# Two cross-attention layers on one core: Gram blocks with a quarter summed by ScalarE, and a rewritten stage between the layers

### Which function is being tuned?

```python
x = x + L0_xattn(layernorm(x), ctx, mask)       # x (16, 56, 256), ctx (16, 1500, 128)
x = x + L0_ffn(layernorm(x))                    # einsum('btd,rde->bte') / sqrt(8) + bias
x = x + L1_xattn(layernorm(x), ctx)
x = x + L1_ffn(layernorm(x))                    # 16 experts, top 4, and a shared one

def L0_xattn(h, c, mask):                       # 16 heads of 128, 8 key/value heads repeated
    attn = softmax(where(mask, (h @ Wq) @ (c @ Wk).T / sqrt(128), -inf))
    return (attn @ (c @ Wv)) @ Wo

def L1_xattn(h, c):                             # 16 heads, 16 key/value heads
    q, k = rmsnorm(h @ Wq, gq), rmsnorm(c @ Wk, gk)      # over the 128 of each head
    attn = softmax(q @ k.T / sqrt(128))
    return (attn @ (c @ Wv)) @ Wo
```

### What was edited?

First attention: each tile of 125 rows now has four blocks of two fp32r matmuls, 36 N and 12 A a batch, where before there were 42 N of two and 6 A of three matmuls. In an A block VectorE multiplies as in N, and ScalarE sums each head from SBUF. The fold of Wv and Wo moves into the last batch as side jobs V, with their loads. Between the layers, the work goes by halves of the tokens in the order of `MID`; the squares of all 16 heads are summed into 16 rows of one bank, one root and one reciprocal of 16 x 448 serve a half, and each head's row is spread with two fp32r matmuls; the reciprocal of `rk` is cut in 16. In the second attention the sums come out of two matmuls with ones on all partitions, and VectorE inverts 128 x 448 twice; `spread` is gone.

```diff
-NPROD, LAG_N, NLOW = 4, 2, 4
-BLOCKS = [(t, g) for t in range(NT) for g in range(DVE_G + t % 2)]
-SQUARED = [t for t in range(NT) if t % 2 == 0]
+NPROD, NPROD_ACT, LAG_N, NLOW = 5, 2, 3, 4
+NBLK = NT * DVE_G
-STEPS = ["MNMANM", "MNMNNM"] + ["NMNAMNM", "NMNNMNM"] * 2 + ["NNMANMN", "NNMNNMN", "NNMANMN", "NTNNTNN", "NANNNN", ""]
+STEPS = ["MNMNM", "MNAMNMN", "NMNAMNNM", "NMANMNM", "NMNAMNNM", "NMNAMNM", "ANMNNMN", "NNMANMN", "NAMNNMA", "NTANTNN", "ANNA", ""]
...
+            if b == B - 1 and 3 <= t < 3 + G0:
+                STEP_JOBS[b, t].append(add("V", b))
@@ first_attention
+            sp.wait_ge(s.ctx_lo, NLOW * B)
+            sp.dma_start(m.wvT[:, :, :], a.wvT0).then_inc(s.ld_wv, 16)
+            sp.wait_ge(s.pv, NT * (B - 1))
+            sp.wait_ge(s.side_pe, last_of(B - 2, "MTNA") + 1)
+            sp.dma_start(m.vo[:, :, :], a.wo0).then_inc(s.ld_wo, 16)
...
-                bank = side[n % 3]
                 for c in range(4):
-                    sq = bank[0:KT, 128 * c:128 * c + 128]
-                    last = act.activation(sq, sq, ACT.Square, accum_out=msq[:, t, 12 + c:13 + c])
-                last.then_inc(s.side_act, 1)
+                    whole = prod_act[at % NPROD_ACT][:, c, :]
+                    last = act.activation(whole, whole, ACT.Copy, accum_out=msq[:, t, 12 + c:13 + c])
+                last.then_inc(s.sum_act, 1)
...
+                    for c in range(2):
+                        last = pe.matmul(bank[:, D * c:D * c + D], m.wvT[:, i, :], m.vo[:, 2 * i + c, :], start=True, stop=True)
                 else:
-                    if kind == "A":
-                        pe.matmul(bank[0:KT, :], clo[b % 2][:, keys], m.norm_hi[:, cols], start=True, stop=False)
@@ second_attention
-                dve.reciprocal(m.inv[0:QBLK, :], norm_banks[0:QBLK, 0, 0:TT]).then_inc(s.inv, 1)
+                need(dve, s.o_done, 2 * b)
+                for half in range(2):
+                    dve.reciprocal(inv[:, half, :], norm_banks[:, half, 0:HALF]).then_inc(s.inv, 1)
...
-                for j in range(QBLK):
-                    last = pe.matmul(norm_banks[:, 0, 0:TT], m.row_of[0:KT, 127 - j:255 - j], acc[:, TT * j:TT * j + TT],
-                                     start=j == 0, stop=j == QBLK - 1)
+                for half in range(2):
+                    last = pe.matmul(norm_banks[:, half, 0:HALF], m.ones[0:KT, :], acc[:, HALF * half:HALF * half + HALF],
+                                     start=True, stop=True)
@@ between_layers (rewritten)
+MID = [("y", 0, 0), ("y", 0, 1), ("y", 1, 0), ("o", 0, 0), ("o", 0, 1), ("ya", 1, 1)]
+MID += [("t1", 0, 0), ("t1", 0, 1), ("f", 0, 0), ("f", 0, 1), ("y", 1, 1), ("t2", 0, 0), ("t2", 0, 1), ("o", 1, 0), ("o", 1, 1)]
+for h in range(H + 1):
+    MID += [("q", 0, h)] if h < H else []
+    MID += [("ms", 0, h - 1)] if h >= 1 else []
+    MID += [("t1", 1, 0), ("t1", 1, 1), ("f", 1, 0), ("f", 1, 1)] if h == 5 else []
+    MID += [("t2", 1, 0), ("t2", 1, 1)] if h == 10 else []
+for h in range(H + 6):
+    MID += [("q", 1, h)] if h < H else []
+    MID += [("ms", 1, h - 1)] if 1 <= h <= H else []
+    MID += [("r", 0, h - 5)] if 5 <= h < H + 5 else []
+    MID += [("k", 0, h - 6)] if h >= 6 else []
+for h in range(H + 1):
+    MID += [("r", 1, h)] if h < H else []
+    MID += [("k", 1, h - 1)] if h >= 1 else []
...
+                if kind == "ms":
+                    pe.matmul(bk[7][:, 0:HALF], m.row_of[:, 127 - i:255 - i], sq[i % 2][:, :], start=i == 0, stop=i == H - 1).then_inc(s.ms, 1)
...
+                elif kind == "r":
+                    one = ident_r[:, i:i + 1].to_broadcast([128, 128])
+                    pe.matmul(bank[:, 0:HALF], one, rlo[half][:, :], start=True, stop=False)
+                    last = pe.matmul(bank[:, 0:HALF], one, rhi[half][:, :], start=False, stop=True)
...
+                dve.reciprocal(rinv[half][:, :], std[half][:, :]).then_inc(s.rinv, 1)
...
+                    dve.scalar_tensor_tensor(qn[i % 2][:, :].rearrange("p (b q) -> p b q", q=QS), wide(bank), gain[:, 0:1],
+                                             qs_of(half, i), ALU.mult, ALU.mult).then_inc(s.on_dve, 1)
+                    if half == 0:
+                        dve.reciprocal(m.rk[:, i, :, :], m.rk[:, i, :, :]).then_inc(s.rk_inv, 1)
```

More of the change, by code:

```diff
@@ L311, in first_attention @@
         prod = [sb(f"prod{i}", [KT, 4, C], F32) for i in range(NPROD)]
+        prod_act = [sb(f"prod_act{i}", [KT, 4, C], F32) for i in range(NPROD_ACT)]
         msq = sb("msq", [KT, NT, H], F32)
@@ L432, in _ @@
                         if JOBS[n].kind == "A":
-                            norms(n)
+                            add_up(n)
+                        if JOBS[n].kind == "V":
+                            i = JOBS[n].i
+                            act.wait_ge(s.side_pe, n + 1)
+                            act.activation(m.vo[:, 2 * i:2 * i + 2, :], side[n % 3][:, :], ACT.Copy).then_inc(s.side_act, 1)
                 values_out(b)
@@ L696, in second_attention @@
         "ld_land", "ld_nat0", "ld_nat1", "ctx_hi", "ctx_lo", "q_hi", "q_lo", "scores", "scaled", "probs", "pv", "acc",
-        "den", "inv", "spread", "o_raw", "o_done"])
+        "den", "inv", "o_raw", "o_done"])
     LAG, NP = 2, 3
@@ L831, in normalise @@
                 o = m.qs[:, bass.ds(b, 1), :, :].rearrange("p o (a h) q -> p (o a) (h q)", a=2)
-                dve.wait_ge(s.spread, 2 * b + 2)
-                dve.tensor_tensor(o, norm_banks[:, :, 0:HALF], o, ALU.mult).then_inc(s.o_done, 1)
+                for half in range(2):
+                    dve.wait_ge(s.inv, 2 * b + half + 1)
+                    dve.tensor_tensor(o[:, half, :], inv[:, half, :], o[:, half, :], ALU.mult).then_inc(s.o_done, 1)
             def body(b, par, nxt, nxt2):
@@ L885, in sums @@
                 pe.wait_ge(s.acc, (NT - 1) * (b + 1))
-                need(pe, s.o_done, b)
-                for j in range(QBLK):
-                    last = pe.matmul(norm_banks[:, 0, 0:TT], m.row_of[0:KT, 127 - j:255 - j], acc[:, TT * j:TT * j + TT],
-                                     start=j == 0, stop=j == QBLK - 1)
+                need(pe, s.inv, 2 * b)
+                for half in range(2):
+                    last = pe.matmul(norm_banks[:, half, 0:HALF], m.ones[0:KT, :], acc[:, HALF * half:HALF * half + HALF],
+                                     start=True, stop=True)
                 last.then_inc(s.den, 1)
[L892 to L899, removed]
             def body(b, par, nxt, nxt2):
@@ L918, in _, with taken, layer_norm_half_vector, layer_norm_half_scalar @@
             sums(B - 1)
-            spread(B - 1)
+MID = [("y", 0, 0), ("y", 0, 1), ("y", 1, 0), ("o", 0, 0), ("o", 0, 1), ("ya", 1, 1)]
[13 more added lines that the diff above has]
+    MID += [("k", 1, h - 1)] if h >= 1 else []
+RING = [job for job in MID if job[0] not in ("ms", "ya")]
+NRING = 7
+TAKEN_BY = {"y": "act", "t1": "act", "t2": "act", "q": "act", "k": "act", "o": "dve", "f": "dve", "r": "dve"}
+def taken(job):
+    return sum(TAKEN_BY[j[0]] == TAKEN_BY[job[0]] for j in RING[:RING.index(job) + 1])
+def layer_norm_half_vector(dve, m, s, half):
+    tiles = range(4 * half, 4 * half + 4)
+    for j in tiles:
+        dve.bn_stats(m.stats[:, j, :], m.x[:, j, :]).then_inc(s.ln_stats, 1)
+    for j in tiles:
+        dve.wait_ge(s.ln_stats, j + 1)
+        dve.bn_aggr(m.meanvar[:, j, :], m.stats[:, j, :]).then_inc(s.ln_aggr, 1)
+    four = slice(4 * half, 4 * half + 4)
+    dve.wait_ge(s.ln_aggr, 4 * half + 4)
+    dve.tensor_scalar(m.vareps[:, four], m.meanvar[:, four, 1], LN_EPS, None, ALU.add).then_inc(s.ln_var, 1)
+    dve.wait_ge(s.ln_std, half + 1)
+    dve.reciprocal(m.rstd[:, four], m.std[:, four]).then_inc(s.ln_rstd, 1)
+    dve.wait_ge(s.ln_rstd, half + 1)
+    for j in tiles:
+        dve.tensor_scalar(m.xn[:, j, :], m.x[:, j, :], m.meanvar[:, j, 0:1], m.rstd[:, j:j + 1],
+                          ALU.subtract, ALU.mult).then_inc(s.xn, 1)
+def layer_norm_half_scalar(act, m, s, half):
+    four = slice(4 * half, 4 * half + 4)
+    act.wait_ge(s.ln_var, half + 1)
+    act.activation(m.std[:, four], m.vareps[:, four], ACT.Sqrt).then_inc(s.ln_std, 1)
 def between_layers(nc, m, a, tag, sem):
@@ L925, in between_layers @@
     s2 = semaphores(sem, tag + "2", LN_SEMAPHORES)
[L926 to L934, removed]
+    s = semaphores(sem, tag, ["ld_fac", "ld_bias", "ld_wq", "ld_wk", "ld_g", "ready", "on_act", "on_dve", "fac", "gain",
+                 "zero", "ident_r", "bias", "rk_std", "rk_inv", "sq", "ms", "std", "rinv", "r_hi", "r_lo", "qn"])
     with ExitStack() as ctx:
@@ L961, in _ @@
             sp.dma_start(fac[:, :, :, :], a.factors).then_inc(s.ld_fac, 16)
             sp.dma_start(bias[:, :], a.bias.to_broadcast([TT, D])).then_inc(s.ld_bias, 16)
+            sp.dma_start(gains[:, :], a.gains).then_inc(s.ld_g, 16)
             sp.dma_start(wq[:, :, :], a.wq1).then_inc(s.ld_wq, 16)
             sp.dma_start(wkT[:, :, :], a.wkT1).then_inc(s.ld_wk, 16)
```

(89 more changed lines are left out.)

275 lines of the change are left out of this document (114 added, 161 removed).

### Where does the old version spend its time?

The page is one execution under the profiler, slowest core; times in us unless marked ns, Lnnn a source line. Parts: engine busy times, 40 slices in busy tenths (PEclk is TensorE's granted clock), DMA queues, the critical chain, the costliest instruction groups (busy, mean ns, idle before and its releaser), DMA issues. The chain is left out here.

```text
span 2375.1 us, 27437 instructions
## 1 busy us (share of the span) xinstructions
PE 2218.0 (93%) x9314; PEld 1610.4 (68%) x9314; DVE 1570.5 (66%) x2570; ACT 827.6 (35%) x1751; POOL 1405.8 (59%) x1145
## 2 busy tenths in 40 slices
PE   8899999999999999999997598799999999976998
PEld 5477777777777777777774343477777777744887
DVE  2588888888888888888871689444444444404666
ACT  2233333333333333333331144334434344311332
POOL 0288887888777888877880000577777777602221
PEclk9799999999999999999998899899999999997999
DMA  2100000000000000000003000111011111010111
GB/s 86 52 21 20 27 27 14 26 13 27 27 27 14 27 14 27 27 27 14 1 1 150 0 0 0 66 52 53 27 52 46 33 52 33 7 69 14 40 46 36
DMA packets 14706, 76.79 MB, mean 32 GB/s; under 512 B 1698, under 2 KB 2178, under 8 KB 13218
## 3 DMA queue, kind: packets, MB, share of 16 engines
q1 hardware_dynamic: 14578, 75.18, 9.4%
HBM read 74.26 MB, written 0.92 MB: 32 GB/s over the span
## 5 line engine op out<-in xcount | busy, mean ns | idle before, releaser
L469 POOL TENSOR_TENSOR l_prod<-l_prod 125x256 f32<-125x256 f32 x672 | 483.9, 739 | 227.9 <-DVE l_prod L531 225.3
L531 DVE TENSOR_TENSOR l_prod<-l_side,l_xq 125x512 f32<-125x512 f32 x672 | 460.5, 685 | 92.7 <-PE l_side L661 87.0
L412 ACT ACTIVATE l_probs<-l_slots,mask_bias 125x448 f32<-125x448 f32 x384 | 240.8, 635 | 567.9 <-PE l_slots L603 567.7
L815 DVE TENSOR_TENSOR l_scaled<-l_slots,rk 125x896 f32<-125x896 f32 x192 | 209.6, 1091 | 308.8 <-PE l_slots L868 306.6
L795 POOL TENSOR_TENSOR l_acc<-l_acc,l_probs 125x896 f32<-125x896 f32 x160 | 337.5, 2109 | 116.6 <-ACT l_probs L757 114.1
L660 PE MATMUL l_side<-norm_lo,l_chi 128*125 128x512 f32 x768 | 379.5, 494 | 5.4 <-DVE l_prod L531 5.3
L612 PE MATMUL l_psO<-l_probs,l_nat 125*128 125x448 f32 x768 | 349.0, 538 | 0.0
L463 POOL TENSOR_TENSOR l_acc<-l_acc,l_probs 125x896 f32<-125x896 f32 x160 | 338.1, 2113 | 0.0
L879 PE MATMUL l_psO<-l_probs,l_nat 125*128 125x448 f32 x768 | 320.1, 539 | 2.1 <-ACT l_probs L757 2.1
L757 ACT ACTIVATE l_probs<-l_scaled 125x896 f32<-125x896 f32 x192 | 182.7, 952 | 348.5 <-DVE l_scaled L815 336.7
L661 PE MATMUL l_side<-norm_hi,l_chi 128*125 128x512 f32 x768 | 302.5, 394 | 0.0
(11 more groups left out here) (181 smaller groups left out, 3725.8 us busy)
## 6 DMA issues: line engine op xcount, KB each, us to landing
l_land<-in_ctxT SPq DMA_DIRECT2D x32, 750.0 KB, 4.3
l_nat<-in_ctxN SPq DMA_DIRECT2D x32, 750.0 KB
post_we<-in_experts SPq DMA_DIRECT2D x20, 384.0 KB, 3.1
pre_wqT<-in_wqT SPq DMA_DIRECT2D x1, 2048.0 KB, 7.3
mid_wo<-in_wo SPq DMA_DIRECT2D x1, 2048.0 KB, 10.7
mid_fac<-in_factors SPq DMA_DIRECT2D x1, 2048.0 KB, 15.3
mid_wq<-in_wq SPq DMA_DIRECT2D x1, 2048.0 KB, 20.2
post_wo<-in_wo SPq DMA_DIRECT2D x1, 2048.0 KB, 9.5
```

Source lines behind the costliest of these rows:

```text
L412: act.activation(P[t % NP][:, HALF * i:HALF * i + HALF], bank_of("S", t, i)[0:KT, 0:HALF], ACT.Exp, bias=m.mask_bias[:, b, t:t + 1]).then_ ...
L469: pool.tensor_tensor(buf[:, :, 0:C // 2], buf[:, :, 0:C // 2], buf[:, :, C // 2:C], ALU.add).then_inc(s.half_sum, 1)
L531: dve.tensor_tensor(prod[g % NPROD][:, :, :], bank, xt.unsqueeze(1).to_broadcast([KT, 4, C]), ALU.mult).then_inc(s.side_dve, 1)
L815: dve.tensor_tensor(scaled[t % 2][:, :].rearrange("p (a h q) -> p a h q", a=2, q=QS), src, rk.to_broadcast([KT, 2, H // 2, QS]), ALU.mult) ...
```

### What were the times without the change?

| | |
|---|---|
| median of 3 runs | 2378.61 us (2377.42 to 2379.19) |
| profiled execution | 2376.87 us, span 2375.1 us, mean granted TensorE clock 0.972 |
| busy over the span | PE 2218.0, DVE 1570.5, POOL 1405.8, ACT 827.6 us |
| 200 to 1180 us, first attention (980 us) | PE 975.0, DVE 837.4, POOL 797.8, ACT 363.6 us, clock 1.00 |
| 1254 to 1276 us, weights loaded and folded (22 us) | PE 9.5, DVE 5.0, ACT 4.4 us, clock 0.69; one wait of 12.6 us for the load of wo |
| 1276 to 1325 us, values through the folded weights (49 us) | PE 48.3 us, clock 1.00 |
| 1325 to 1370 us, layer norms, feed-forward (45 us) | PE 15.5, DVE 39.4, ACT 8.6 us, clock 0.70 |
| 1370 to 1480 us, queries (110 us) | PE 100.9, DVE 103.6, ACT 52.9 us, clock 1.00 |
| 1640 to 2100 us, second attention (460 us) | PE 448.4, POOL 322.0, DVE 199.5, ACT 173.5 us, clock 0.99 |

### What happened to the run time?

New time over old: 0.960, so faster.

The changed kernel takes 2284.46 us (median of 4, 2280.39 to 2284.99) against 2378.9 us: a ratio of 0.960, 95% interval 0.9586 to 0.9615, or 94.4 us less. The profiled execution has a span of 2282.9 us at a mean granted clock of 0.979.

What follows compares the result with a forecast made beforehand. TensorE was taken to bound both attention stages, but not the stretch between them, with VectorE's reciprocals. Terms -22 + 7 - 53 - 38 + 4 = -102 us, with 5 us given back, gave 2282 us, range 2262 to 2306.

Steps and rivals of the forecast that it cites:

- The total: Whole kernel: -102 us in sum, 5 us given back for local waits in the first attention, 2282 us; chance of faster 0.96.
- Each of 32 rounds pays a 2.94 us reciprocal: Between the attentions, 1254.4 to 1492.6 us: TensorE doesn't bound; each of 32 rounds pays a 2.94 us reciprocal on VectorE.
- The stage summed by TensorE's work: Between the layers: 172 us of TensorE work, norm waits perhaps 5, filling, draining and second inverse 8; 185 for 238, -53 us.
- The fold of the two weights: First attention, last batch: the folded weights cost it +7 us; between the layers the load wait of 12.6 us goes.
- The Gram blocks: First attention: 96 instead of 102 Gram matmuls a batch, 96 fewer give -22 us; 5 us given back for VectorE's order.
- The second attention: Sums and spread, 3.9 us a batch, become two matmuls of 1.5: -38 us; VectorE's 5.9 us inversion, mostly hidden, costs +4.
- The strongest way to slower: Second attention: 5.9 us exposed every batch (+94); first: VectorE's order stalls 3 us a batch (+48); 2415 us, slower 0.03.

### Why was the prediction right, and where it missed?

Differences between kernels are those of their ratios to the kernel before, each measured beside it, times 2379 us.

**The total.** It gave 2282 us and 2284.46 were measured. The main cause of the 94 us is the stage between the two attentions: 238.2 us before, 180.7 us after. The second attention gave 27 us and the first 9. Which part of the stage's change did what can be read from a kernel that lies between the two. With the halves of the tokens worked off in turn (nothing else changed against the changed kernel) the stage takes 197.2 us, in three pieces: values 48.2, norms and feed-forward 28.6, queries 120.4. Before, it was folding 22.1, values 48.3, norms and feed-forward 45.8, queries 122.0. So of the 57.5 us, 22.1 are the fold of the weights with its load wait, moved out; 17.2 are in the norms and the feed-forward, by the trace 10.4 of them because a 19.3 us reciprocal of 125 x 3072 no longer stands on their path on VectorE (it is now in 16 pieces beside the queries) and the rest with the norms taken by halves; 16.5 are the one half's work filling the other half's waits; and only 1.6 are the queries with the norms of all 16 heads at once.

**"Each of 32 rounds pays a 2.94 us reciprocal" as what the stage loses: right as a reading, misleading as a cause.** With the reciprocal cut to a quarter in the kernel before, the queries fell from 122.0 to 98.4 us and the kernel by 23 us, so it did bound them. But the change doesn't get these 23 us: with the old rounds (one head and one half of the tokens each, 32 reciprocals) put back into the kernel with the halves in turn, the queries took 123.5 us against 120.4, and the kernel stood at a ratio of 0.9679 against 0.9660, 4.5 us with intervals that meet. In place of the 32 reciprocals stand two of 2.9 us, 13 us of TensorE's matmuls that spread the inverses, and a wait of 4.4 us behind the second inversion in VectorE's queue. In the 14 us around that wait (1396 to 1410 us in the changed kernel) the granted clock is 0.76 of the 2.4 GHz, in the 40 us before and the 16 us behind it 1.00; but over the whole of the queries it was 0.96 with the old rounds as without them, so the clock doesn't tell the two apart. No run has the 32 rounds together with the overlapped halves. With the rounds VectorE was busy in 113.5 of the 123.5 us of the queries, so the other half's norms would have found little room there; what taking the reciprocals away is worth in the overlapped stage stays open. That VectorE reciprocals cost so much more than other operations agrees with the Trainium skill, "VectorE: DVE Perf Modes", the section on the fixed hardware budget, which describes the reciprocal as an iterative divide that repeats 8 times on the pipe; in this trace one takes 2.94 us where the multiplication of the same shape takes 0.68.

**The stage summed by TensorE's work (172 us, +5 for norms, +8 for filling and draining, -53 us): right.** It was 173.7 us busy, 180.7 long; the norms cost it nothing instead of 5 us. The sum came out because it was made from TensorE's passes and not from the reciprocals taken away.

**The fold of the two weights, +7 us in the last batch: right.** Put back between the layers it made the stage 18 us longer and the last batch 6 us shorter; the whole kernel was 7 us slower. The traces leave 10 to 11 us at the end of the queries, of which 3 are lost again in the last stage, which varies by that much.

**The Gram blocks, -22 us, with 5 us given back for VectorE's order: the step that failed, by its reason.** With the old Gram blocks put back alone the kernel took 2300.26 us, a ratio of 0.9657 against 0.960, 14 us more; so 14 us were gained. The size of 17 net was near; the reason wasn't. VectorE's order cost little: TensorE's wait for its products at a batch's start grew from 5.3 to 8.7 us in 14 waits. What the sum left out was ScalarE's queue. The new blocks have ScalarE sum 4 heads of a product in SBUF after VectorE's multiplication, and with such a block last in each batch, ScalarE's conversion of the next batch's context and queries to high parts starts behind it. TensorE waits for the queries' high part at each batch's start, which the table of waits gives as 6.9 us in 14 waits and none before. Exchanging two blocks of that step, so that none is last, brought the kernel to 2268.84 us, 15 us less: this wait was gone, and the one for VectorE still 8.7 us. The whole Gram change was then worth 28 us, more than the 22 that the matmuls alone explain (96 of them, which start 0.23 us apart). What the other 6 us are was not tried. That the engine takes its instructions strictly in order is what the Trainium skill says of ScalarE's queue, a strict FIFO, in "PSUM — Partial Sum Buffer", section "Engine vs sequencer instructions"; the trace agrees, the conversion starting 0.1 us after the start of the last sum in both orders.

**The second attention, -38 us for the sums and the spread of their inverses, +4 for VectorE's longer inversion: the direction right, 7 us too much.** It gained 29.3 us in 15 periods, 2.0 us each, and lost 2.7 us in its tail: 26.6 us. The two new matmuls took the 1.5 us that were forecast, but the old short ones took 3.5 us from start to start and not 3.9, which was TensorE's busy time with the drawn ends in it: 2.0 us a batch and not 2.4. And the saving was counted 16 times although the last batch has nothing to overlap with, and the two long reciprocals stand there in the chain: 5 us of the miss. In the other batches they were hidden whole, where 0.3 us a batch was forecast: TensorE has no wait in the table from 1460 to 2000 us. VectorE around them in the changed kernel, timeline:

```profile
1477.50 1.09 DVE L834 TENSOR_TENSOR l_scaled<-l_slots,rk 125x896 f32<-125x896 f32 x1 [1.63 <-PE l_slots L890]
1479.00 5.77 DVE L847 RECIPROCAL l_inv<-l_norm 128x448 f32<-128x448 f32 x2 [0.41 <-PE l_norm L910]
1484.69 1.03 DVE L834 TENSOR_TENSOR l_scaled<-l_slots,rk 125x896 f32<-125x896 f32 x1
1485.63 1.15 DVE L855 TENSOR_TENSOR qs<-l_inv,qs 128x448 f32<-128x448 f32 x2
1486.70 2.08 DVE L834 TENSOR_TENSOR l_scaled<-l_slots,rk 125x896 f32<-125x896 f32 x2
1490.02 1.09 DVE L834 TENSOR_TENSOR l_scaled<-l_slots,rk 125x896 f32<-125x896 f32 x1 [1.24 <-PE l_slots L890]
```

Tiles come every 2.7 us. The scaling that follows the reciprocals is late, two tiles are scaled without a pause, and from 1490 us on VectorE waits for TensorE again. The strongest way to slower, 5.9 us exposed in every batch, would have needed this catching up to fail.

### What carries over to other kernels?

Sum the work of the engine that will bound a rewritten stage, and not the instructions that disappear from another: here, with the halves in turn, taking 32 reciprocals away was worth about 3 us, because matmuls and a wait took their place, while working by halves, filling one half's waits with the other half's work and moving a 19 us operation off the path gave 34 us. When work moves to a lightly used engine, look at what stands behind it in that engine's queue: one block summed last delayed the next batch by 1 us each time, in an engine busy 474 of 980 us. And where matmuls are drawn longer than they are apart, read a wait from the starts, since the idle time shown is only a part of it; and price work that is to go by starts too, since busy time counted 3.9 us where 3.5 could be saved.

### What did the runs show that was not expected?

Exchanging two Gram blocks at the end of a batch gave 15 us, where the table of waits showed 6.9 us for the wait that it removed. A reciprocal's time goes by its columns: 0.85 us for 112 (on 8 partitions), 1.34 for 192, 2.91 to 2.94 for 448 on 16 as on 128 partitions, 19.3 for 3072. In the stretch from 1396 to 1410 us, where TensorE had a single long wait, 4.4 us up to 1399 us, the granted clock was 0.76, that is partly at the lower of the two levels, 1.2 GHz.
